# A pre-norm graph layer on one core: the second feed-forward product in float32 with nodes on partitions, and the inner norm's value made on ScalarE

**Profile.** One profiled execution on the slowest core, in us unless ns is written; L12 is line 12 of the kernel. 1 busy time (PEld: TensorE's weight loads), 2 busy tenths in 40 slices (PEclk: granted clock), 3 DMA queues, 4 the chain that ended last, 5 costly groups with the idle time before them and its releaser, 6 DMA issues.

```text
span 1385.0 us, 26209 instructions
## 1 busy us (share of the span) xinstructions
PE 1103.2 (80%) x5566; PEld 860.5 (62%) x5566; DVE 1130.1 (82%) x5051; ACT 909.4 (66%) x1941; POOL 1151.3 (83%) x1217
## 2 busy tenths in 40 slices
PE   1724645445421999999999999999999999999998
PEld 1724635445421677777777777777777777777776
DVE  4825646555422999999999999999999999999993
ACT  1312212222111888888888888888888888888885
POOL 4437877777765899999999999999999999999996
PEclk9766675756655999999999999999999999999999
DMA  8994343343232122222222222222222222222221
GB/s 300 352 325 88 67 82 67 68 84 68 25 27 38 51 88 91 68 91 90 69 91 89 70 91 88 71 91 88 71 91 87 72 91 87 72 91 85 74 84 39
DMA packets 86715, 130.23 MB, mean 94 GB/s; under 512 B 21054, under 2 KB 34759, under 8 KB 86680
## 3 DMA queue, kind: packets, MB, share of 16 engines
q1 hardware_dynamic: 65816, 117.01, 25.2%
q0 software_dynamic: 20864, 12.85, 6.9%
HBM read 71.47 MB, written 58.30 MB: 94 GB/s over the span
## 4 chain that ended last, share of the span: by engine, by line
DVE 45%; issue 26%; POOL 13%; DMA 9%; PE 4%; SPq 1%; ACT 1%; DVEq 1%; POOLq 0%; ACTq 0%
POOL aggregate_table L394 8%; DVE raw L763 6%; DVE z L820 5%; DMA aggregate_table<-fill_rows 5%; DVE w L794 5%; DVE raw L787 5%; POOL xs L380 5%; DVE raw L738 4%; DVE y L722 4%; DVE x L733 3%; DVE mv L751 3%; DMA aggregate_table<-sums,where_i 2%; DVE mv L776 2%; DVE mv L801 2%; DVE var L781 1%
## 5 line engine op out<-in xcount | busy, mean ns | idle before, releaser
L507 ACT ACTIVATE hT<-ps_h,bf_all 128x512 f32<-128x512 f32 x392 | 270.9, 692 | 7.3 <-PE ps_h L884 1.1
L417 POOL TENSOR_TENSOR hT_lo<-hT,hT_hi 128x512 fp32r<-128x512 f32 x196 | 246.7, 1279 | 3.3 <-ACT hT_hi L512 3.3
L449 POOL TENSOR_SCALAR xn<-x,r,nb 128x128 f32<-128x128 f32 x392 | 206.3, 538 | 19.8 <-POOL nb L443 19.8
L394 POOL DMA_INDIRECT aggregate_table<-sums,where_i x100 | 163.7, 1637 | 54.2 <-issue 30.1
L899 PE MATMUL ps_y<-hT,wf 128*128 128x512 f32 x392 | 200.4, 593 | 1.3 <-ACT hT L507 1.3
L434 POOL TENSOR_TENSOR r<-var,neg_half 128x8 f32<-128x8 f32 x98 | 162.7, 1660 | 18.2 <-DVE var L757 9.0
L884 PE MATMUL ps_h<-xT_hi,wf_hi 128*128 128x512 f32 x392 | 171.8, 438 | 0.6 <-DVE xT_lo L746 0.6
L884 PE MATMUL ps_h<-xT_hi,wf_lo 128*128 128x512 f32 x392 | 154.8, 395 | 0.0
L884 PE MATMUL ps_h<-xT_lo,wf_hi 128*128 128x512 f32 x392 | 154.4, 394 | 0.0
L820 DVE SCALAR_TENSOR_TENSOR z<-w,r,tab 128x128 f32<-128x128 f32 x392 | 120.8, 366 | 37.4 <-DMA tab<-aggregate_table 37.2
L380 POOL DMA_INDIRECT xs<-x_dram,src_i x100 | 100.8, 1008 | 49.8 <-issue 29.2
(11 more groups left out here) (110 smaller groups left out, 2974.4 us busy)
## 6 DMA issues: line engine op xcount, KB each, us to landing
aggregate_table<-fill_rows SPq DMA_DIRECT2D x25, 1024.0 KB, 6.1
xn<-x_dram SPq DMA_DIRECT2D x98, 256.0 KB, 2.8
tab<-aggregate_table SPq DMA_DIRECT2D x98, 256.0 KB, 2.7
out_dram<-y SPq DMA_DIRECT2D x98, 256.0 KB, 2.1
dst_row_i<-dst_dram SPq DMA_DIRECT2D x24, 256.0 KB, 3.8
attr<-edge_attr_dram SPq DMA_DIRECT2D x24, 256.0 KB, 4.0
xs<-x_dram,src_i POOLq DMA_INDIRECT x100, 2.7
aggregate_table<-sums,where_i POOLq DMA_INDIRECT x100, 3.4
```

The source lines that it names most:

```text
L394: nc.gpsimd.indirect_dma_start(table, bass.IndirectOffsetOnAxis(where_i[k][0:parts, j:j + 1], 0), sums[k][0:parts, j, :], None, compute_op ...
L417: nc.gpsimd.tensor_tensor(hT_lo[:, c, :], hT[:, c, :], hT_hi[:, c, :].bitcast(f32), ALU.subtract).then_inc(n_gelu_lo, 1)
L449: last_xn2 = nc.gpsimd.tensor_scalar(xn2[g.slot(2)][:, j, :], x2[g.slot(2)][:, j, :], r3[:, j:j + 1], nb3[:, j:j + 1], ALU.mult, ALU.add)
L507: nc.scalar.activation(hT[:, c, :], ps_h[c % 3][:, :], ACT.Gelu, bias=bf1_all[:, c:c + 1]).then_inc(n_gelu, 1)
```

**Old kernel.**

- time, median of 3 runs: 1386.73 us (1386.53 to 1390.11)
- span of the profiled execution: 1385.0 us
- PE busy (share of the span): 1103.2 us (80%)
- DVE: 1130.1 us (82%)
- ACT: 909.4 us (66%)
- POOL: 1151.3 us (83%)
- chain that ended last: DVE 45%, issue 26%, POOL 13%, DMA 9%, PE 4%

**Computes.**

```python
h = relu(layernorm0(x))                  # no gain, no bias
xn = layernorm(h, g1, b1)
msg = relu(xn[src] + edge_attr)
aggr = segment_sum(msg, dst)
z = (1.0 + eps_gin) * xn + aggr
h1 = relu(z @ Wg1 + bg1) @ Wg2 + bg2
x2 = h + h1
xn2 = layernorm(x2, g2, b2)
f = gelu(xn2 @ Wf1 + bf1) @ Wf2 + bf2    # Wf1 128x512, Wf2 512x128
return x + x2 + f
```

**Modification.** The gelu of every chunk is computed once, in float32. It is the stationary operand of the second product, 128 nodes at a time, with 128 columns of Wf2 moving, so ps_y holds nodes on partitions. The split parts, the copy yT, its transposes and their waits are gone. bf2 is added to the residual on GpSimd (skip, then res). VectorE's w and z, each four operations of 128 columns, become: nb2 = -mean * r on VectorE, t = r * u + nb2 on ScalarE (four operations, between gelu 1 and gelu 2), and z = t * g1 and z + tab on VectorE, 512 columns each. VectorE's operations in a period stand in another order: x2, raw2, xT_lo, raw3, mv2, zT_lo, var2, mv3, raw1, neg3 and var3, y, mv1, nb2, neg1 and var1, z. TensorE's keeps: z transposes, chunks 1 to 3 of the second product of the group before (2, 3, 0, 1 was the order), up 0 and 1, ps_a, up 2, ps_g, up 3, chunk 0, x transposes.

```diff
-                nc.gpsimd.tensor_tensor(hT_lo[:, c, :], hT[:, c, :], hT_hi[:, c, :].bitcast(f32), ALU.subtract).then_inc(n_gelu_lo, 1)
...
+                    nc.gpsimd.tensor_tensor(skip[:, :, :], xn[g.slot(XR)][:, :, :], x2[g.slot(2)][:, :, :], ALU.add).then_inc(n_skip, 1)
+                    pool.wait_ge(n_skip, g.done())
                     if g.low >= XR:
                         pool.wait_ge(n_y, g.done(back=XR))
-                    nc.gpsimd.tensor_tensor(res[g.slot(XR)][:, :, :], xn[g.slot(XR)][:, :, :], x2[g.slot(2)][:, :, :], ALU.add).then_inc(n_res, 1)
+                    nc.gpsimd.tensor_tensor(res[g.slot(XR)][:, :, :], skip[:, :, :], bf2_tiles[:, :, :], ALU.add).then_inc(n_res, 1)
...
-                nc.scalar.activation(yT[:, :], ps_y[:, :], ACT.Identity, bias=bf2_col[:, 0:1]).then_inc(n_yT, 1)
...
-                if g.low >= 1 and c < SPLIT:
-                    act.wait_ge(n_gelu_lo, g.done(SPLIT, back=1) - (SPLIT - 1 - c))
-                elif g.low >= 1:
-                    act.wait_ge(n_used, g.done(HC, back=1) - (HC - 1 - DOWN_ORDER.index(c)))
+                if g.low >= 1:
+                    act.wait_ge(n_used, g.done(HC, back=1) - (HC - 1 - c))
                 nc.scalar.activation(hT[:, c, :], ps_h[c % 3][:, :], ACT.Gelu, bias=bf1_all[:, c:c + 1]).then_inc(n_gelu, 1)
-                if c < SPLIT:
-
-                    if g.low >= 1:
-                        act.wait_ge(n_used, g.done(HC, back=1) - (HC - 1 - DOWN_ORDER.index(c)))
-                    nc.scalar.activation(hT_hi[:, c, :], ps_h[c % 3][:, :], ACT.Gelu, bias=bf1_all[:, c:c + 1]).then_inc(n_gelu_hi, 1)
...
+                if norm:
+
+                    g, k = norm, norm.slot(2)
+                    act.wait_ge(n_nb2, g.done())
+                    if g.low >= 1:
+                        act.wait_ge(n_scaled, g.done(back=1))
+                    for j in range(TILES):
+                        last_t = nc.scalar.activation(t[:, j, :], u[k][:, j, :], ACT.Identity, bias=nb2[:, j:j + 1], scale=r12[k][:, TILES + j:TILES + j + 1])
+                    last_t.then_inc(n_t, 1)
+                if mlp:
                     gelu(mlp, 2)
                 if mean:
                     g = mean
                     act.wait_ge(n_neg1, g.done())
                     if g.low >= 2:
-                        act.wait_ge(n_w, g.done(back=2))
+                        act.wait_ge(n_t, g.done(back=2))
+                        act.wait_ge(n_raw2, g.done(back=2))
...
             def finish(g):
 
                 k = g.slot(2)
-                dve.wait_ge(n_psy, g.done())
+                dve.wait_ge(n_used, g.done(HC))
                 dve.wait_ge(n_res, g.done())
                 if g.low >= 2:
                     dve.wait_ge(stored[k], g.done_in_slot(2, back=2))
-                nc.vector.tensor_tensor(y[k][:, :, :], ps_zy[:, :].rearrange("p (j f) -> p j f", j=TILES), res[g.slot(XR)][:, :, :], ALU.add).then_inc(n_y, 1)
+                nc.vector.tensor_tensor(y[k][:, :, :], ps_y[:, :].rearrange("p (j f) -> p j f", j=TILES), res[g.slot(XR)][:, :, :], ALU.add).then_inc(n_y, 1)
...
+                if norm2:
+
+                    dve.wait_ge(n_x2, norm2.done())
+                    for j in range(TILES):
+                        last_raw = nc.vector.bn_stats(raw3[:, j, :], x2[norm2.slot(2)][:, j, :])
+                    last_raw.then_inc(n_raw3, 1)
...
+                if gin:
+
+                    g = gin
+                    dve.wait_ge(n_zT, g.done())
+                    if g.low >= 1:
+                        dve.wait_ge(n_psa, g.done(back=1))
+                    nc.vector.tensor_tensor(zT_lo[:, :], ps_z[:, :], zT_hi[:, :].bitcast(f32), ALU.subtract).then_inc(n_zlo, 1)
...
+                if mean:
+
+                    g = mean
+                    dve.wait_ge(x_in[g.slot(XR)], g.done_in_slot(XR))
+                    for j in range(TILES):
+                        last_raw = nc.vector.bn_stats(raw1[:, j, :], xn[g.slot(XR)][:, j, :])
+                    last_raw.then_inc(n_raw1, 1)
...
-                    if norm.low >= 1:
-                        dve.wait_ge(n_z, norm.done(back=1))
-                    for j in range(TILES):
-                        last_w = nc.vector.scalar_tensor_tensor(out=w[:, j, :], in0=u[norm.slot(2)][:, j, :], scalar=mv2[:, j, 0:1], in1=g1_eps[:, :],
-                                                                op0=ALU.subtract, op1=ALU.mult)
-                    last_w.then_inc(n_w, 1)
+                if mlp and mlp.low >= 1:
+                    finish(mlp.after(-1))
                 if mean:
                     dve.wait_ge(n_raw1, mean.done())
                     nc.vector.nop(nofuse=True)
                     for j in range(TILES):
                         last_mv = nc.vector.bn_aggr(mv1[:, j, :], raw1[:, j, :])
                     last_mv.then_inc(n_mv1, 1)
+                if norm:
+                    g, k = norm, norm.slot(2)
+                    dve.wait_ge(n_r12, g.done())
+                    if g.low >= 1:
+                        dve.wait_ge(n_t, g.done(back=1))
+                    nc.vector.scalar_tensor_tensor(out=nb2[:, :], in0=mv2[:, :, 0], scalar=-1.0, in1=r12[k][:, TILES:2 * TILES],
+                                                   op0=ALU.mult, op1=ALU.mult).then_inc(n_nb2, 1)
...
-                    dve.wait_ge(n_r12, g.done())
-                    dve.wait_ge(n_w, g.done())
-                    dve.wait_ge(tab_in[k], g.done_in_slot(2))
+                    dve.wait_ge(n_t, g.done())
                     if g.low >= 2:
                         dve.wait_ge(n_psz, g.done(back=2))
-                    for j in range(TILES):
-                        last_z = nc.vector.scalar_tensor_tensor(out=z[k][:, j, :], in0=w[:, j, :], scalar=r12[k][:, TILES + j:TILES + j + 1],
-                                                                in1=tab[k][:, j, :], op0=ALU.mult, op1=ALU.add)
-                    last_z.then_inc(n_z, 1)
-                if mlp and mlp.low >= 1:
-                    finish(mlp.after(-1))
+                    g1_by_tile = g1_eps[:, :].rearrange("p (j f) -> p j f", j=TILES)
+                    nc.vector.tensor_tensor(z[k][:, :, :], t[:, :, :], g1_by_tile, ALU.mult).then_inc(n_scaled, 1)
+                    dve.wait_ge(n_scaled, g.done())
+                    dve.wait_ge(tab_in[k], g.done_in_slot(2))
+                    nc.vector.tensor_tensor(z[k][:, :, :], z[k][:, :, :], tab[k][:, :, :], ALU.add).then_inc(n_z, 1)
...
                 if c == 3:
-                    pe.wait_ge(n_gelu_hi, g.done(SPLIT) - (SPLIT - 1))
+                    pe.wait_ge(n_gelu, g.done(HC) - (HC - 1))
...
-                first, last = c == DOWN_ORDER[0], c == DOWN_ORDER[-1]
-                if first and g.low >= 1:
-                    pe.wait_ge(n_yT, g.done(back=1))
-                if c < SPLIT:
-                    pe.wait_ge(n_gelu_lo, g.done(SPLIT) - (SPLIT - 1 - c))
-                    nc.tensor.matmul(ps_y[:, :], wf2_hi[:, c, :], hT_hi[:, c, :], start=first, stop=False)
-                    nc.tensor.matmul(ps_y[:, :], wf2_lo[:, c, :], hT_hi[:, c, :], start=False, stop=False)
-                    nc.tensor.matmul(ps_y[:, :], wf2_hi[:, c, :], hT_lo[:, c, :], start=False, stop=last).then_inc(n_used, 1)
-                else:
-                    pe.wait_ge(n_gelu, g.done(HC) - (HC - 1 - c))
-                    nc.tensor.matmul(ps_y[:, :], wf2[:, c, :], hT[:, c, :], start=first, stop=last).then_inc(n_used, 1)
-
-            def mlp_rows(g):
-                pe.wait_ge(n_yT, g.done())
-                if g.low + 3 < GROUPS:
-                    pe.wait_ge(n_zlo, g.after(3).done())
-                else:
+                if c == 0 and g.low >= 1:
                     pe.wait_ge(n_y, g.done(back=1))
-                transposes(ps_zy, yT).then_inc(n_psy, 1)
+                pe.wait_ge(n_gelu, g.done(HC) - (HC - 1 - c))
+                for j in range(TILES):
+                    last_y = nc.tensor.matmul(ps_y[:, j * P:(j + 1) * P], hT[:, c, j * P:(j + 1) * P], wf2[:, c, :],
+                                              start=(c == 0 and j == 0), stop=(c == HC - 1 and j == TILES - 1))
+                last_y.then_inc(n_used, 1)
...
-                        for c in DOWN_ORDER[1:]:
+                        for c in range(1, HC):
                             down(mlp.after(-1), c)
...
-                        mlp_rows(mlp.after(-1))
...
-                    down(mlp, DOWN_ORDER[0])
+                    down(mlp, 0)
```

More of the change, by code:

```diff
@@ L51, in gnn_layer @@
     HC = HIDDEN // P
-    SPLIT = 2
-    DOWN_ORDER = (*range(SPLIT, HC), *range(SPLIT))
     LN_EPS = 1e-5
@@ L89, in gnn_layer @@
         b1_rows = sb("b1_rows", [P, P])
-        g1_eps = sb("g1_eps", [P, P])
+        g1_eps = sb("g1_eps", [P, ROWS])
         b1_tiles = sb("b1_tiles", [P, ROWS])
@@ L104, in gnn_layer @@
         bg2_parts = sb("bg2_parts", [P, ROWS], f32r)
-        bf2_col = sb("bf2_col", [P, 1])
```

(74 more changed lines are left out.)

10 lines of the change are left out of this document (removed).

**After the run.** Change in run time: +3.8%.

The changed kernel took 1440.74 us (median of 4 runs, 1438.24 to 1442.63), the kernel before 1387.51 us beside it: a ratio of 1.0383, 95% interval 1.0367 to 1.0399. It is slower by 53 us.

What follows compares the result with a forecast made beforehand. It took the z ring (9.35 us) and the x2 path (10.1 us), averaged over two groups, as the bound: period 9.65 us, 23 us more over 97 groups, 2 us less at the tail, 1406 us, range 1362 to 1430.

Steps and rivals of the forecast that it cites:

- the ring: Node loop: z through TensorE, ScalarE's aT, gelu 1 and t, back to VectorE's z; put at 9.35 us a round.
- a second path: Node loop: x2 through var, r, r3, nb3, xn2 to the x transposes, ahead of z's on TensorE; put at 10.1 us.
- The new product costs TensorE nothing: Second product: four chunks of about 3.55 us replace 1.40, 1.72 and 0.44 us, so TensorE gains nothing.
- VectorE's work falls from 9.4 to 7.8 us a period: VectorE swaps w and z, 2.3 us, for two 512-wide operations, about 1.3, and loses the L757 stall.
- The four operations of t: Term of the z ring on ScalarE: four 128-wide operations, 1.3 us.
- The two z operations with hand-offs: Term of the z ring on VectorE: two 512-wide operations and their hand-offs, 1.35 us.
- The other terms: Rest of the z ring: transposes 0.44 us; up 0, up 1 and ps_a 2.4; aT and gelu 1 1.2.
- the average with the path from x2 over the powers to xn2: Ring and second path go round together in two groups: (9.35 + 10.1) / 2 = 9.7 us, taken as 9.65.
- The 2 us less at the tail: End of the kernel: two stages are gone, so 2 us less.
- 23 more: Node loop: 0.24 us a group longer over 97 groups, 23 us more.
- The way to the other side: The two paths overlap better than added, the period falls to TensorE's 9.05 to 9.2 us, about 1360 us; faster 0.32.

Runs made afterwards that it cites:

- the product alone: The changed kernel with the new second product kept but w and z back on VectorE, no t on ScalarE: 1388.7 us, 1.0011 of the kernel before.
- the one with the old product: The kernel before with its old second product, but t on ScalarE and VectorE's operations in the changed kernel's order: 1637.7 us in one run.

**Why the prediction named the side and the ring but fell short of the time.**

The prediction was 1406 us with a range up to 1430; the time was 1440.7. Two things were right: the kernel is slower, and z, made through ScalarE, closes a ring of dependences (a chain of waits that comes back to the same operation one group later) that sets the period. But the step from the one to the other was luck. The ring was priced at 9.35 us, which is below the 9.416 us of the kernel before, and by itself would have forecast a slightly faster kernel. The sum came out slower only through its average with a second path, which does not bind. The size was wrong in two steps.

**The main cause.** The kernel is slower because each z now hangs on ScalarE, and the ring that this closes is longer than the period of before. In the changed kernel each z waits for t on ScalarE, t stands behind gelu 1 and aT, aT waits for the products of the z before, and these stand on TensorE behind three chunks of the second product and up 0 and 1. The chain of waits goes round this in 9.96 us, and the mean period is 9.935 us against 9.416 before. The period, 97 times, makes 50.3 us of the 53.2. With the new product kept and z made on VectorE again, out of the ring, the kernel took 1388.7 us (ratio 1.0011, a period of 9.43). With chunk 1 of the product moved to the end of the period, out of the ring, it took 1410.1 us with the same instructions. With the variance operations moved earlier in VectorE's order, xn2 on GpSimd was over before z began, the first z operation was 0.116 us shorter and the kernel took 1427.6 us, 13 us less, where 0.116 x 97 gives 11. With t ahead of gelu 1 it took 1435.9 us, hardly less: gelu 1 left the ring, but xn2 then ran beside z and TensorE waited 1.3 us for it in every second period.

**The new product costs TensorE nothing: right.** It was put at 3.55 us of TensorE in place of 3.56. On the chain three chunks took 2.68 us, as forecast (2.67), and the product alone left the time within 0.2%.

**VectorE's work falls from 9.4 to 7.8 us a period, as the stall of the 128x4 var operation goes: right in kind, and worth nothing.** That operation fell from 1015 to 152 ns, VectorE's busy time from 395.6 to 303.4 us in the same 400 us, which is 7.5 us a period. (The terms as listed, 1.0 and 0.9 us off 9.4, also give 7.5 and not 7.8.) The place of the work was taken by a wait of 2.3 us for t. In the trace before, the stalled operation (L757) began about 0.3 us after the start of GpSimd's add of two SBUF tiles (L426) and ended 0.02 us after its end, in each of the 43 periods of 900 to 1300 us:

```profile
1006.06 1.30 POOL L426 TENSOR_TENSOR res<-xn,x 128x512 f32<-128x512 f32 x1
...
1006.36 1.02 DVE L757 SCALAR_TENSOR_TENSOR var<-var,mv 128x4 f32<-128x4 f32 x1
```

The Trainium skill, "SBUF — State Buffer", section "SBUF: two separate sides", says that a VectorE operation with two SBUF inputs and a GpSimd operation that reads SBUF need the same ports, which the one that starts first holds for its whole instruction. The trace agrees, with the 0.02 us above.

**First failed step: the ring itself, put at 9.35 us, is 9.96.** Two terms were too small. The four operations of t were put at 1.3 us, which is what four operations with one operand per partition take (u, 1.28). They took 1.65 us and a gap of 0.02. t has both a bias and a scale per partition: 488 ns each against 399 for u with a bias alone and 409 for h with a scale alone. That is 0.37 us. The Trainium skill, "ScalarE: Activation LUTs", section "What ACT_TABLE_LOAD costs", gives about 93 ns for each such operand. The trace agrees, with 89 and 79. The two z operations with hand-offs: put at 1.35 us, 1.67 in the chain (0.81 and 0.70 with the gaps behind them), as the second must wait until the first has landed and the first runs into the end of xn2 on GpSimd (808 ns against 692 where xn2 is over). That is 0.32 us. The other terms (transposes 0.66 against 0.44; up, ps_a 2.13 against 2.4; aT and gelu 1 1.15 against 1.2) cancel to within 0.1.

**Second failed step: the average with the path from x2 over the powers to xn2.** That path was put at 10.1 us and added to the ring, and half of the sum was taken as the period. (Its terms as listed add up to 9.9 and not 10.1, which would have put the average at 9.6.) In the trace it is 9.4: x2 begins at 1001.20, xn2 is done at 1009.88 and the x transposes at about 1010.6, while TensorE begins z's transposes at 1011.20 only.

```profile
1001.20 0.68 DVE L712 TENSOR_TENSOR x<-ps_g,h 128x512 f32<-128x512 f32 x1
...
1008.15 1.73 POOL L441 TENSOR_SCALAR xn<-x,r,nb 128x128 f32<-128x128 f32 x4 [0.20 <-POOL nb L435]
...
1010.13 0.60 PE L843 MATMUL ps_x<-ident,xn 128*128 128x128 f32 x4
```

Most of the difference is xn2, 1.73 us in place of 2.15, since w and z no longer run beside it. At a ring of 9.96 this path has some 0.6 us of slack, and no engine waits for xn2. So the average did not apply: it added 0.3 us to the ring's 9.35 for a path that sets nothing, and that made good about half of what the two terms of the ring were short. The path is not without effect: through the overlap of xn2 and z it is what the 13 us above came from. And it becomes a limit when the ring is cut: with chunk 1 moved out, TensorE waited up to 0.7 us for xn2, which then took 651 ns a piece in place of 448.

**The small terms.** The 2 us less at the tail were 2.6. From the 1386.7 us of before, 23 more and 2 less give 1408; the 1406 is what they give from the profiled span of 1385.0.

**The way to the other side, two paths that overlap well and a period of 9.05 to 9.2:** no kernel here came below 9.4, not even the one without the ring. There GpSimd's powers, xn2, xT_hi, xT_lo and the operations ahead of the inner norm's variance close a ring of 9.45 us, as its waits show. In no kernel was the period as short as the 9.05 us that TensorE's instructions were estimated to add up to, and moving chunk 1 changed the time by 31 us with TensorE's instructions the same.

**Left open.** The first x2 came 5.5 us later than before in the profiled executions. In the six other kernels it came 1.9 to 3.5 us later, also in the one with the old product, which lacks the change's load of bf2 for every partition. One profiled execution each does not tell a cost of the change from a difference between executions. It is at most 5.5 of the 53 us.

**What to carry to other kernels.**

In a software pipeline with fixed orders on several engines, a busy sum per engine is only a lower bound: list each ring of dependences that closes within one or two periods, and put every operation in it at the price of its own form and neighbours. Taking 1.8 us a period off the busiest engine bought nothing here, as z now hung on an engine that reached t late in its own order. Moving an operation out of one ring puts it into another (gelu 1 here), so the whole set of rings has to be added up again before a reorder is worth building.

**What the runs showed of the hardware.**

- VectorE's operations with two SBUF inputs and GpSimd's operations ran longer where they fell beside each other. A piece of xn2 took 448 ns where z did not run beside it, and 614 and 651 ns in the mean with z beside some of the pieces; the 128x4 power took 1012 ns alone and 1375 beside w; the first z operation took 692 ns alone and 1864 beside GpSimd's two-tile subtraction. The victim's end hung on the other's end: a 128x4 VectorE operation of 152 ns ended 0.02 us after GpSimd's add, every time, and with the old product and t on ScalarE each z operation ended 0.55 us after a subtraction, in every period of 900 to 1300 us.
- A chain of 24 float32 passes of 128 columns, each with a weight load of its own (192 ns busy), took 2.68 us, 0.112 us each. Float32 passes of 512 columns in the kernel before took 0.43 us from start to start, which is 0.107 us for 128 columns. By this estimate a new weight load for each 128 columns cost about 0.005 us a pass.
